# A graph attention layer: adjacency counts moved between steps, a count that leaves TensorE, and a new first and last batch

### What is the reference?

```python
Wh  = h @ W                                   # h is x
e   = leaky_relu(Wh1 + Wh2, 0.2)              # per head, from Wh and the two halves of a
att = softmax(where(adj == 0, -9e15, e)) * adj_weight   # adj_weight is adj
out = elu(att @ Wh)
x   = layernorm(x + out)
```

### What was edited?

Seven things change together:

- The neighbour counts and squares of `adj` rows are made two a step, in steps 0 and 1, instead of one in each step.
- The count of large rows: no matmul; VectorE's sum per partition is moved to one partition by a transfer in step 2 and reduced by VectorE in step 3.
- elu takes one more ScalarE pass per tile: `exp(-relu(-z))`, with -1 added afterwards, instead of `min(exp(z), 1)`. The exp of a tile stands behind the split of `xT` in ScalarE's order.
- First batch: all eight blocks of `W` have places of their own (`z` and `x_row`), the first two tiles of `xT` come in four pieces each, and PE runs nine matmuls on a constant tile first. The third tile's `Wh` goes to two of the four banks of the aggregation.
- The groups of tiles 2 and 3 are aggregated tile by tile.
- The variance comes directly from the square, by a scale of 1/32.
- Tail: tile 3 is finished in halves, and VectorE normalises tiles 2 and 3.

The core of the diff (ScalarE splits the pieces and `W` in the same order as VectorE; the arithmetic of the variance is left out):

```diff
-        W_place = [z[:, k, :] for k in range(T)]
+        W_place = [z[:, k, :] for k in range(T)] + [x_row[:, k, :] for k in range(T)]
+        PIECE = K // T
+        def split_place(n):
+            if n == 2:
+                return [w[:, T - 1, :].rearrange("p (k i) -> p k i", k=K) for w in (Wh_high, Wh_low)]
+            return [w[:, n % 2, :, :] for w in (xT_high, xT_low)]
+        def Wh_bank(n, h):
+            return hp_ps[h] if n == 2 else Wh_ps[n % 2][h]
         e_place = [e_buf[:, t % 2, :] for t in range(T)]
...
-        HP_ORDER = [(0, 0), (1, 0), (0, 1), (1, 1), (2, 0), (3, 0), (2, 1), (3, 1)]
-        HP_AFTER = [3, 4, 7, 8]
+        ROOT = 1.0 / 32.0
+        assert ROOT * ROOT * D == 1.0
+        HP_ORDER = [(0, 0), (1, 0), (0, 1), (1, 1), (2, 0), (2, 1), (3, 0), (3, 1)]
+        HP_AFTER = [3, 4, 6, 8]
...
+            def load_piece(n, i):
+                sp.dma_start(xT_raw[:, n, PIECE * i:PIECE * (i + 1), :].rearrange("p k i -> p (k i)"),
+                             xT[n, :, PIECE * P * i:PIECE * P * (i + 1)]).then_inc(piece_loaded[n][i], 16)
+            def load_W(k):
                 sp.dma_start(W_place[k], W[k, :, :]).then_inc(W_loaded[k], 16)
-            for k in range(T, K):
-                sp.wait_ge(W_low_ready, k - T + 1)
-                sp.dma_start(W_place[k - T], W[k, :, :]).then_inc(W_loaded[k - T], 16)
+            for i in range(T):
+                load_piece(0, i)
+                if i == 0:
+                    sp.dma_start(W_place[0][:, 0:BANK], W[0, :, 0:BANK]).then_inc(W_loaded[0], 16)
+                    sp.dma_start(W_place[0][:, BANK:D], W[0, :, BANK:D]).then_inc(W_loaded[K], 16)
+                else:
+                    load_W(2 * i)
+                load_piece(1, i)
+                load_W(2 * i + 1)
+            sp.wait_ge(piece_low, 2 * T - 1)
+            load_xT(2, 0)
             sp.dma_start(e_buf[:].rearrange("p q d -> p (q d)"), a.to_broadcast([P, 2 * D])).then_inc(a_loaded, 16)
             for t in range(T):
                 load_adj(t, t)
                 load_adjT(t, t)
+            sp.wait_ge(piece_low, 2 * T)
+            load_xT(3, 1)
             for t in range(T):
+                sp.wait_ge(W_low_ready, T + t + 2)
                 load_x(t, t)
...
                     n = T * b + t
-                    if t < T - 2 or not last:
-                        sp.wait_ge(xT_low_ready, n + 1)
+                    if t == 2:
+                        sp.wait_ge(wide_ready, b + 1)
+                        sp.dma_start(wide_flat[:], wide_rows[:]).then_inc(wide_moved, 16)
+                    if (t < T - 2 or not last) and not (first and t < 2):
+                        sp.wait_ge(xT_low_ready, n - 1)
                         load_xT(n + 2, t % 2)
                     if not first:
                         sp.wait_ge(residual_ready, n - T + 1)
@@ -202,29 +243,39 @@
                         if t > 0:
                             store(n - T - 1, t - 1)
                     if not last:
...
+                        for u in range(2 * t, min(2 * t + 2, T)):
+                            sp.wait_ge(cnt_ready, T * b + u + 1)
+                            sp.wait_ge(adj_sq_ready, T * b + u + 1)
+                            load_adj(T * b + u + T, u)
                         sp.wait_ge(adjT_low_ready, n + 1)
...
-            for t in range(T):
+            m = T * (B - 1)
+            for t in range(2):
+                store(m + t, t)
+            sp.wait_ge(tail_norm_ready, 1)
+            sp.dma_start(out[m + 2, :, :], z[:, 2, :]).then_inc(out_stored[2], 16)
+            for h in range(HALVES):
+                cols = slice(h * BANK, (h + 1) * BANK)
+                sp.wait_ge(tail_norm_ready, 2 + h)
+                sp.dma_start(out[m + 3, :, cols], z[:, 3, cols]).then_inc(out_stored[3], 16)
+            for t in range(T - 1):
                 sp.wait_ge(out_stored[t], 16 * B)
+            sp.wait_ge(out_stored[T - 1], 16 * (B + 1))
...
@@ -232,25 +283,31 @@
             def first_products():
                 for k in range(K):
-                    pe.wait_ge(W_low_ready, k + 1)
                     for t in range(2):
-                        if k == 0:
-                            pe.wait_ge(xT_low_ready, t + 1)
-                        for h in range(HALVES):
-                            done = product(t, k, h)
+                        piece = 2 * (k // PIECE) + t + 1
+                        high, low = xT_high[:, t, k, :], xT_low[:, t, k, :]
+                        halves = [(Wh_ps[t][h][:], slice(h * BANK, (h + 1) * BANK)) for h in range(HALVES)]
+                        pe.wait_ge(piece_high, piece)
...
+                            pe.wait_ge(W_high_ready, h + 1 if k == 0 else k + 2)
+                            nc.tensor.matmul(to, high, W_high[:, k, cols], start=(k == 0), stop=False)
+                        pe.wait_ge(piece_low, piece)
+                        for h, (to, cols) in enumerate(halves):
+                            nc.tensor.matmul(to, low, W_high[:, k, cols], start=False, stop=False)
+                        for h, (to, cols) in enumerate(halves):
+                            pe.wait_ge(W_low_ready, h + 1 if k == 0 else k + 2)
+                            done = nc.tensor.matmul(to, high, W_low[:, k, cols], start=False, stop=(k == K - 1))
                             if k == K - 1:
                                 done.then_inc(Wh_done, 1)
-            def count_wide(b):
-                pe.wait_ge(wide_ready, b + 1)
-                nc.tensor.matmul(hp_ps[0][0:1, 0:1], wide_rows[:], ones[:],
-                                 start=True, stop=True).then_inc(wide_summed, 1)
             def aggregate(b, first, adj_parts):
                 for g, (t, h) in enumerate(HP_ORDER):
                     cols = slice(h * BANK, (h + 1) * BANK)
                     if not first or g >= 4:
...
+                    elif g < 2:
+                        pe.wait_ge(Wh_a_ready, 2 * 2 + g + 1)
...
-            pe.wait_ge(const_ready, 6)
+            pe.wait_ge(warm_ready, 1)
+            for i in range(9):
+                nc.tensor.matmul(hp_ps[3][:], warm[:, 0:P], warm[:], start=True, stop=True)
             def batch(b, first, last):
                 if first:
                     first_products()
                 for t in range(2 if first else 0, T):
                     n = T * b + t
-                    pe.wait_ge(xT_low_ready, n + 1)
+                    pe.wait_ge(xT_low_ready, n - 1)
                     for h in range(HALVES):
-                        pe.wait_ge(Wh_a_ready, 2 * (n - 2) + h + 1)
+                        if not (first and t == 2):
+                            pe.wait_ge(Wh_a_ready, 2 * (n - 2) + h + 1)
                         for k in range(K):
-                            if t == T - 1 and h == 1 and k == 2:
-                                if not first:
-                                    pe.wait_ge(z_ready, 8 * b)
-                                count_wide(b)
                             if t == T - 1 and h == 1 and k == K - 1:
                                 pe.wait_ge(wide_count_ready, b + 1)
-                            done = product(t, k, h)
+                            done = product(t if first else None, t, k, h)
                         done.then_inc(Wh_done, 1)
                 wide = pe.value_load(wide_count[0:1, 0:1], min_val=0, max_val=N)
...
+            def below_zero(m, t, place=e_place):
+                nc.scalar.activation(place[t], z[:, t, :], ACT.Relu, scale=-1.0).then_inc(below_ready, 1)
             def exp_z(m, t, place=e_place):
-                nc.scalar.activation(place[t], z[:, t, :], ACT.Exp).then_inc(exp_ready, 1)
...
@@ -333,32 +412,36 @@
                         if t > 1:
                             act.wait_ge(sq_ready, n - T - 1)
+                        below_zero(n - T, t)
+                    if not (first and t < 2) and (t < T - 1 or not last):
+                        act.wait_ge(Wh_done, 2 * n)
+                        split_xT(xT_high[:, (t + 1) % 2, :, :], (t + 1) % 2, 2 * b + (t + 1) // 2)
+                    if not first:
                         exp_z(n - T, t)
-                    if not (first and t == 0) and (t < T - 1 or not last):
-                        act.wait_ge(Wh_done, 2 * n)
-                        split_xT(n + 1, (t + 1) % 2, 2 * b + (t + 1) // 2 + 1)
                     act.wait_ge(adjT_float, n + 1)
                     if not first:
                         act.wait_ge(hp_done, 8 * b)
                     nc.scalar.activation(adjT_high[:, t, :], adjT_raw[:, t, :], ACT.Copy).then_inc(adjT_high_ready, 1)
-                    act.wait_ge(adj_loaded[t], 16 * (b + 1))
-                    if not first or t > 0:
-                        act.wait_ge(adj_sq_ready, n)
-                    nc.scalar.activation(adj_sq[:], adj_row[:, t, :].bitcast(I32), ACT.Square,
-                                         accum_out=adj_sq_sum[:, t:t + 1]).then_inc(adj_sq_ready, 1)
```

(178 more changed lines are left out.)

70 lines of the change are left out of this document (36 added, 34 removed).

### What does the profiler show before the change?

One profiled execution on the slowest core, in us unless ns is written; L12 is line 12 of the kernel. 1 busy time (PEld: TensorE's weight loads), 2 busy tenths in 40 slices (PEclk: granted clock), 3 DMA queues, 4 the chain that ended last, 5 costly groups with the idle time before them and its releaser, 6 DMA issues.

```text
span 2002.9 us, 28614 instructions
## 1 busy us (share of the span) xinstructions
PE 1891.2 (94%) x8256; PEld 1551.2 (77%) x8256; DVE 1480.4 (74%) x2825; ACT 855.0 (43%) x1385; POOL 305.2 (15%) x1034
## 2 busy tenths in 40 slices
PE   7999999999999999999999999999999999999995
PEld 6877787777787777877778777778777787777784
DVE  5777777777777777777777777777777777777776
ACT  4334443344443444444444434443444443344434
POOL 0111111111111111111111111111111111111112
PEclk9999999999999999999999999999999999999998
DMA  7234433334333444334443334443344443334322
GB/s 283 90 133 137 147 135 127 126 136 168 126 126 125 141 153 147 121 128 139 136 160 125 127 122 147 157 136 118 127 152 136 147 136 126 126 136 168 126 95 85
DMA packets 93477, 273.99 MB, mean 137 GB/s; under 512 B 10384, under 2 KB 10384, under 8 KB 93328
## 3 DMA queue, kind: packets, MB, share of 16 engines
q1 hardware_dynamic: 93456, 273.72, 39.9%
HBM read 206.57 MB, written 67.11 MB: 137 GB/s over the span
## 4 chain that ended last, share of the span: by engine, by line
PE 50%; DVE 27%; ACT 14%; issue 8%; ACTq 1%; POOL 0%; DVEq 0%; DMA 0%; POOLq 0%
PE hp_ps L259 12%; PE hp_ps L261 12%; PE Wh_ps L228 9%; PE Wh_ps L230 9%; PE Wh_ps L229 9%; DVE z L417 6%; DVE xT_low L389 6%; DVE e_buf L412 5%; ACT Wh_high L354 4%; ACT z L314 4%; DVE Wh_low L426 3%; DVE Wh_a L430 3%; ACT e_buf L309 2%; ACT adj_sq L348 2%; DVE adjT_raw L394 2%
## 5 line engine op out<-in xcount | busy, mean ns | idle before, releaser
L228 PE MATMUL Wh_ps<-W_high,xT_high 128*128 128x512 f32 x2048 | 809.8, 395 | 11.4 <-DVE W_low L495 7.8
L229 PE MATMUL Wh_ps<-W_high,xT_low 128*128 128x512 f32 x2048 | 804.1, 393 | 0.0
L230 PE MATMUL Wh_ps<-W_low,xT_high 128*128 128x512 f32 x2048 | 803.9, 393 | 0.0
L228 PEld LDWEIGHTS Wh_ps<-W_high,xT_high 128*128 128x128 f32 x2048 | 389.6, 190 | 93.4 <-issue 7.8
L230 PEld LDWEIGHTS Wh_ps<-W_low,xT_high 128*128 128x128 f32 x2048 | 388.8, 190 | 82.1
L229 PEld LDWEIGHTS Wh_ps<-W_high,xT_low 128*128 128x128 f32 x2048 | 389.9, 190 | 80.3
L426 DVE TENSOR_TENSOR Wh_low<-Wh_ps,Wh_high 128x512 fp32r<-128x512 f32 x256 | 177.1, 692 | 304.8 <-ACT Wh_high L354 302.4
L344 ACT ACTIVATE adjT_high<-adjT_raw 128x512 fp32r<-128x512 f32 x128 | 80.9, 632 | 751.3 <-DVE adjT_raw L394 751.3
L261 PE MATMUL hp_ps<-Wh_low,adjT_high 128*128 128x512 f32 x1024 | 398.5, 389 | 1.9 <-issue 1.9
L259 PE MATMUL hp_ps<-Wh_high,adjT_high 128*128 128x512 f32 x1024 | 398.7, 389 | 0.0
L485 DVE TENSOR_TENSOR z<-hp_ps,att_scale 128x512 f32<-128x512 f32 x256 | 171.3, 689 | 134.9 <-PE hp_ps L261 129.2
(11 more groups left out here) (61 smaller groups left out, 1180.0 us busy)
## 6 DMA issues: line engine op xcount, KB each, us to landing
xT_raw<-in_xT SPq DMA_DIRECT2D x128, 512.0 KB, 4.5
x_row<-in_x SPq DMA_DIRECT2D x128, 512.0 KB, 3.3
out<-z SPq DMA_DIRECT2D x128, 512.0 KB, 2.9
adj_row<-in_adj SPq DMA_DIRECT2D x128, 256.0 KB, 3.2
adjT_raw<-in_adjT SPq DMA_DIRECT2D x128, 256.0 KB, 3.4
z<-in_W SPq DMA_DIRECT2D x8, 512.0 KB, 5.4
e_buf<-in_a SPq DMA_DIRECT2D x1, 1024.0 KB, 8.3
```

Of the source, the lines that this page charges most:

```text
L228: nc.tensor.matmul(to, high, W_high[:, k, cols], start=(k == 0), stop=False)
L229: nc.tensor.matmul(to, low, W_high[:, k, cols], start=False, stop=False)
L230: return nc.tensor.matmul(to, high, W_low[:, k, cols], start=False, stop=(k == K - 1))
```

### How fast was the old version?

| | |
|---|---|
| median of 3 runs | 2010.07 us (2009.01 to 2013.69) |
| profiled execution | 2004.73 us, its span 2002.9 us |
| TensorE (PE) busy | 1891.2 us, 94% |
| PE weight load busy | 1551.2 us, 77% |
| VectorE (DVE) busy | 1480.4 us, 74% |
| ScalarE (ACT) busy | 855.0 us, 43% |
| GpSimd (POOL) busy | 305.2 us, 15% |
| bytes moved | 273.99 MB, 137 GB/s |
| granted TensorE clock, mean | 0.986 |

### What was expected?

The prediction took TensorE to bound the kernel. From 2010 us it subtracted 66 (middle), 7 (start) and 9 (tail) to reach 1928 us, and predicted 1930 us, 1914 to 1952 in 8 of 10 cases.

### What happened to the run time?

Run time went down by 3.7%.

| | before | after |
|---|---|---|
| median | 2009.94 us (2009.01 to 2013.69, 4 runs) | 1936.57 us (1935.08 to 1936.78, 4 runs) |
| profiled execution, span | 2004.73, 2002.9 us | 1936.64, 1934.8 us |
| TensorE busy | 1891.2 us, 94% | 1879.7 us, 97% |
| VectorE busy | 1480.4 us, 74% | 1487.4 us, 77% |
| ScalarE busy | 855.0 us, 43% | 978.0 us, 51% |

The ratio is 0.963, with a 95% interval of 0.9613 to 0.9647.

A forecast was written before the change was run, and what follows sets the result against it.

The forecast's parts named there:

- this wait goes whole, and 0.3 us come back before the fifth group: Middle batches: TensorE's count wait, about 2.5 us, goes; of a new 1.0 us wait for the fifth group's bank, 0.3 remains.
- 66 us for the middle: Middle batches: 2.2 us less TensorE waiting in each of 30 batches, 66 us saved in all.
- The start: First 40 us: 15 us lost to late operands and a slow beginning; all of W in flight and dummies save 7 us.
- The tail: Last 18 us and more, PE idle: last tile in halves and two normalisations on VectorE save 9 us.
- The way to the other side: All 128 steps: ScalarE's 1.05 us enters VectorE's chain, PE waits, 134 us more, about 2062 us; chance of slower 0.04.

### Why was the prediction right, and where its terms were off?

The forecast was 1930 us (1914 to 1952), and 1936.57 was measured against 2009.94 before. The middle below is the stretch between two marks, VectorE's reciprocal for the first three tiles in the first batch and in the last; this instruction comes once a batch, so it cuts the middle into 31 intervals.

**The main cause.** TensorE's wait of 2.53 us in every middle batch, for the count of large rows, is gone, because that count is now in memory long before the last products of the batch. In the profiled executions 59.1 of 68.1 us came from there. With only the summing moved to steps 0 and 1 and the count done by a transfer, the kernel took 1947.73 us, 60.7 us under the runs of before beside it. With the summing moved and the matmul kept, but half a tile earlier, it took 1947.08 us. It takes both an early sum and an early answer: with the summing moved and the matmul left where it was, 1981.66 us; with the transfer and the summing left in every step, 2006.15 us.

**The step "this wait goes whole, and 0.3 us come back before the fifth group": right in kind, wrong in size.** The forecast read from the timeline that VectorE, which scales the groups, would free the bank of the fifth group 1.0 us late, and took 0.7 us off because a square and a count leave step 3. The first part was right: the new wait is 0.9 us. The deduction was the error. Step 3 did get shorter, from VectorE's cast of `adjT` to the first scaling 11.01 us in place of 11.60. But the rows that left steps 2 and 3 were added to steps 0 and 1, which stand earlier in the same chain. From cast to cast it is now 11.90 us from step 1 to step 2, where it was 11.15, and 10.54 from step 2 to step 3, where it was 11.13; the extra row of step 0 changed nothing (13.32 us both times), since VectorE waits there for TensorE afterwards. So from the cast of step 1 to the first scaling the chain is only 0.4 us shorter (33.45 against 33.88). Most of that is used up because TensorE, apart from its wait of 2.53 us, also reaches the aggregation 0.3 us sooner (25.75 us after that cast, against 28.58 - 2.53 = 26.05). The usual interval fell by 1.56 us (61.0 to 59.44) and not by 2.2. It falls as much without the extra ScalarE pass (59.47), so that pass is not the reason.

**A term that the sum lacked: the clock.** The idle 2.53 us also brought a stretch of 3.4 us at half clock in every third batch, 1.3 us each (62.3 against 61.0). With eleven spare matmuls in place of the wait and nothing else changed, these stretches vanished and the kernel took 1998.14 us, 10.3 less than the runs of before beside it. A remaining wait of 0.9 us a batch brings none. The profiled executions add up so: from the third interval on, the change saves 60.1 us (1782.97 to 1722.91), of which 14.8 are clock (to 1768.22 with the wait filled) and 45.3 shorter batches, 29 times 1.56; the first two intervals give 0.9 back, and the middle gains 59.1. The forecast had 66 us for the middle, all of it as shorter batches. There it was 21 us too high, and the missing term made up for 15 of them, so its 66 looks better than its reasons: that part is luck. The profile before showed a mean clock of 0.986, and the prediction passed over it. The Trainium skill's page "TensorE: Matmul & The Clock Gate", in "Why this matters for your kernels", advises against idle gaps between bursts of matmuls, but names longer gaps than the 2.53 us here. The measurement decides: gaps of 2.53 us once a batch are enough, and their price here is 10 to 15 us.

**The start, forecast at 7 us: right in size.** The first mark comes 7.3 us earlier. In the first 20 us TensorE is busy 17.28 us against 12.19, 3.5 of them with the nine dummies, in the next 20 us 20.00 against 16.45, and the clock is whole. Which of the pieces, the places of `W` and the nine dummies does most was not tried, so the reasons of this term stay open.

**The tail, forecast at 9 us: wrong.** From the end of the last matmul to the end it took 21.0 us before (1981.9 to 2002.9) and 20.8 after (1914.0 to 1934.8). From the scaling of the last group the halves and the shared normalisation do save: 21.0 us fell to 14.1 (1920.66 to 1934.8). But that scaling, which before followed TensorE at once (1981.92), now stands behind other work in VectorE's order and comes 6.7 us after TensorE's end. In a run with that order and ScalarE's changed, the last normalisations came 2.6 us earlier but the end only 0.3 us; by the traces the stores, issued in order of tiles, gave the rest back. The forecast added up the shorter operations and didn't follow the order of three engines.

**The way to the other side, an extra ScalarE pass that delays VectorE in each step by 1.05 us, 134 us in all: didn't happen.** ScalarE's busy time rose by 123 us (855.0 to 978.0), and the usual interval is 59.44 us with the pass and 59.47 without.

**Left open.** The first pass through the aggregation in the loop's code costs the changed kernel an idle 4.7 us and then slow matmuls: that interval is 65.59 us in place of 59.44. The run with only the two middle parts has idle times of 2.2 us and, a batch later, 4.7 us; the one with the early matmul has 3.3 us, and the kernel before 1.9 us. The profile puts the 4.7 us down to VectorE's split of the second half of `Wh`, which the aggregation of the other batches starts without. What TensorE really waits for there was not tried.

### What carries over to other kernels?

A value that steers a branch should be in memory well ahead of the work before the branch: with it only three matmuls ahead, TensorE lost 0.9 us for the value and 0.6 us more at the branch. Moving work out of a critical step gains little if it goes to an earlier step of the same chain, so take the chain's start from the whole batch. The extra row of step 0 cost nothing, since VectorE waits there for TensorE anyway. When a tail is shortened, write down each engine's order, the queue of stores too, before adding up durations.

### What did the runs show of the hardware?

- Idle times of 2.53 us a batch brought TensorE's granted clock to half for 3.4 us in every third batch of 61 us; waits of 1.4 and 0.8 us in one batch brought it in every second; waits of 0.9 and 0.6 us in one batch brought it three times in all; a single wait of 0.9 us a batch brought none. Matmuls then start every 0.43 us and not 0.23.
- Eleven matmuls a batch whose output is never read kept the clock whole from the third batch on: 10.3 us less for a kernel that does more.
- An idle 4.7 us was followed by half clock up to 6 us after TensorE had started again (114.4 to 120.1 us of the kernel after).
- After a late value for a branch TensorE was idle 0.64 us between the last product and the first matmul behind the branch, and 0.7 to 0.8 us in the run with the transfer alone. With the value early this idle time isn't there (the kernel after and the run with the early matmul show none in their usual batches).
- A transfer of 512 bytes from 128 partitions to one took 1.9 us in step 3 and 2.5 to 5.7 us in step 2.
